# Edge layer: gathers also wait for TensorE's sums, and GpSimd writes a spare tile between gathers

## The edit

A quad's gathers also wait until `summed` shows that TensorE has summed the messages made from the rows that they replace. Behind each gather GpSimd writes zeros to a tile of 128x128 numbers that nothing reads (`pause`, one tile per unit of a turn), and a turn starts when the writes of the turn before are done. The count `summed` starts at 16 instead of 8, so the other waits on it are raised by 8 and mean what they did.

```diff
+            pause = sb(f"ae_pause_{tag}", [P, STEP, P], F32, c)
...
+            paused = ph.sem("ae_paused")
...
                     def gather(i, quads):
+                        eng.wait_ge(paused, i * STEP + STEP)
                         for q in range(quads):
                             eng.wait_ge(copied, i * (STEP // QUAD) + q + 1)
+                            eng.wait_ge(summed, i * STEP + (q * QUAD + QUAD))
                             eng.sem_inc(fed, 1)
                             for k in range(q * QUAD, (q + 1) * QUAD):
                                 eng.indirect_dma_start(out=ring[:, k, :], out_offset=None, in_=table,
                                                        in_offset=bass.IndirectOffsetOnAxis(ap=idx[:, k:k + 1], axis=0))\
                                     .then_inc(landed[k], 16)
-
+                                eng.memset(pause[:, k, :], 0.0).then_inc(paused, 1)
+
+                    eng.sem_inc(paused, STEP)
...
-                            eng.wait_ge(summed, i * STEP + (q * QUAD + QUAD))
+                            eng.wait_ge(summed, i * STEP + (q * QUAD + 3 * QUAD))
...
-                                    lambda u: eng.wait_ge(summed, i * STEP + (u | 1) + 1 + 2 * QUAD))
+                                    lambda u: eng.wait_ge(summed, i * STEP + (u | 1) + 1 + 4 * QUAD))
...
-                    eng.sem_inc(summed, 2 * QUAD)
+                    eng.sem_inc(summed, 4 * QUAD)
```

## The program it belongs to

```python
def _L2_gnn_ref(node_features, edge_index, edge_features, W, b, gamma, beta):
    source = edge_index[0]
    target = edge_index[1]
    msgs = jnp.concatenate([node_features[source], edge_features], axis=-1)
    msgs = jax.nn.silu(msgs @ W + b)
    out = jax.ops.segment_sum(msgs, target, num_segments=node_features.shape[0])
    ...
```

## The kernel as it stood

| | |
|---|---|
| median of 3 runs | 6808.95 us (6800.84 to 6812.13) |
| profiled execution: its time, its span | 6810.09 us, 6808.1 us |
| busy in the span: TensorE, VectorE, ScalarE, GpSimd | 5001.8, 4974.7, 3863.1, 4867.7 us |
| stretch 4516 to 5560 us, nearly all of the edge layer: the same | 944.32, 556.52, 723.44, 772.95 us |
| granted TensorE clock in that stretch | 0.89 of full speed |
| gathers of the layer | 808, 957 ns each by the median |

### Its profile

One profiled execution on the slowest core, in us unless ns is written; L12 is line 12 of the kernel. 1 busy time (PEld: TensorE's weight loads), 2 busy tenths in 40 slices (PEclk: granted clock), 3 DMA queues, 4 the chain that ended last, 5 costly groups with the idle time before them and its releaser, 6 DMA issues. The chain is left out here.

```text
span 6808.1 us, 132540 instructions
## 1 busy us (share of the span) xinstructions
PE 5001.8 (73%) x25128; PEld 3583.0 (53%) x25129; DVE 4974.7 (73%) x11551; ACT 3863.1 (57%) x9075; POOL 4867.7 (71%) x4954
## 2 busy tenths in 40 slices
PE   6563277777748777776888888769999974777775
PEld 5452155555525555554555555546666653555553
DVE  6665377777757777777999999865555566777777
ACT  2341267767727776762555555437667753666664
POOL 0577677777767777766888888767777765777774
PEclk5555589999969999998999999979899886999998
DMA  5222255555425555533777777534444433545453
GB/s 169 66 69 56 74 135 135 135 138 135 109 69 138 135 135 137 135 100 105 204 204 205 205 204 204 158 92 128 127 129 128 127 88 108 135 134 137 134 136 95
DMA packets 582368, 894.74 MB, mean 131 GB/s; under 512 B 308787, under 2 KB 359136, under 8 KB 581876
## 3 DMA queue, kind: packets, MB, share of 16 engines
q0 software_dynamic: 245984, 649.30, 35.0%
q1 hardware_dynamic: 335876, 218.84, 12.0%
q10 hardware_dynamic: 416, 25.60, 1.1%
HBM read 859.36 MB, written 59.47 MB: 135 GB/s over the span
## 5 line engine op out<-in xcount | busy, mean ns | idle before, releaser
L1516 POOL DMA_INDIRECT at_ring<-tab_s,at_idx x808 | 776.5, 961 | 278.4 <-issue 224.8
L2431 POOL DMA_INDIRECT ae_ring<-tab_a,ae_idx x808 | 773.1, 957 | 268.7 <-issue 243.3
L1516 POOL DMA_INDIRECT at_ring_0b<-tab_s,at_idx_0b x808 | 770.8, 954 | 255.1 <-issue 219.8
L1516 POOL DMA_INDIRECT at_ring_0a<-tab_s,at_idx_0a x808 | 768.2, 951 | 255.4 <-issue 216.2
L2019 POOL DMA_INDIRECT ad_ring<-tab_qv,ad_idx x808 | 769.4, 952 | 250.7 <-issue 212.2
L1694 PE MATMUL at_po_0a<-at_rows_0a,at_hot_0a 128*128 128x264 f32 x1616 | 464.9, 437 | 134.5 <-DVE acc L1565 55.2
L1694 PE MATMUL at_po_0b<-at_rows_0b,at_hot_0b 128*128 128x264 f32 x1616 | 461.9, 434 | 131.2 <-DVE acc L1565 54.1
L1694 PE MATMUL at_po<-at_rows,at_hot 128*128 128x260 f32 x1616 | 461.8, 435 | 78.4 <-DVE at_begin L111 29.0
L2213 PE MATMUL ad_pk<-node_a,ad_hr 128*128 x1616 | 403.9, 393 | 139.3 <-DVE ad_prod L2096 106.5
L2579 PE MATMUL ae_pM<-ae_we,ae_featT 64*128 64x256 f32 x1616 | 427.6, 407 | 95.2 <-DVE ae_pre L2539 95.2
L565 POOL DMA_INDIRECT recs_s<-rnk_recs_now,rnk_pos_now x294 | 287.9, 979 | 266.6 <-ACT rnk_before L540 177.3
(11 more groups left out here) (534 smaller groups left out, 13346.2 us busy)
## 6 DMA issues: line engine op xcount, KB each, us to landing
at_rr_0a<-relrow_d SPq DMA_DIRECT2D x102, 256.0 KB
at_rr_0b<-relrow_d SPq DMA_DIRECT2D x102, 256.0 KB
ad_rr<-relrow_d SPq DMA_DIRECT2D x102, 256.0 KB
at_rr<-relrow_s SPq DMA_DIRECT2D x102, 256.0 KB
ae_feat<-attr_pad SPq DMA_DIRECT2D x808, 32.0 KB
rnk_lrow<-lorow_f SPq DMA_DIRECT2D x98, 256.0 KB
attr_pad<-in_edge_attr_dram ACTq DMA_DIRECT2D x1, 25000.0 KB, 81.4
at_ring_0a<-tab_s,at_idx_0a POOLq DMA_INDIRECT x808
```

What stands on the lines that cost most here:

```text
L1516: eng.indirect_dma_start(out=ring[:, t.slot * STEP + u, :], out_offset=None, in_=table, in_offset=bass.IndirectOffsetOnAxis(ap=idx[:, t.sl ...
L2431: eng.indirect_dma_start(out=ring[:, k, :], out_offset=None, in_=table, in_offset=bass.IndirectOffsetOnAxis(ap=idx[:, k:k + 1], axis=0))\
```

## A guess before measuring

GpSimd's gathers, nearly without slack, were to bound the edge layer: 113 us of writes, less 16 of waits and some 10 of backlog, about 85, taken as 75 for overlap, giving 6884 us, range 6840 to 6915.

## Measured

The edit cost 1.4% of the run time.

The kernel takes 6905.11 us after the change (median of 6, 6902.32 to 6906.75) against 6810.54 us before (median of 6): the ratio is 1.0139, with a 95% interval of 1.0126 to 1.0152. So it is 1.4% slower, by 94.6 us between the medians; the two profiled executions are 86.8 us apart (6896.89 and 6810.09 us), which the interval also holds.

A forecast was written before the change was run, and what follows sets the result against it.

The forecast's parts named there:

- GpSimd paces the layer: Edge layer: 808 gathers in 1032.6 us have only some 16 us of waits, so added work makes GpSimd the slowest engine.
- wait for TensorE's sums: GpSimd's added wait should cost nothing: a turn has some 22 us, a quad's sums come some 10 us after its gathers.
- The cost of a write: Between gathers: a 128-column write takes about 0.24 us and adds about 0.14 us, 113 us over 808 gathers.
- overlap: Writes may overlap their neighbours a little, so the layer's cost was taken as 75 us instead of about 85.
- The wait at the head of a turn: GpSimd's wait for the writes of the turn before; the prediction's sum has no term for it.
- 16 for waits: GpSimd's 16 us of waits for ScalarE's indices go, since GpSimd becomes the slowest engine.
- The way to the other side: Write occupies only 0.15 us inside the 0.30 us gap between gathers; time stays 6810 us; within 0.2% given 0.11.

## Afterwards

### Why the prediction was right, and where its sum was off

The forecast was 6884 us, in a range of 6840 to 6915, slower with a chance of 0.85; measured were 6905 us. The direction and the cause were right. That the sum came so close was partly luck: it charged 46 us too much for the writes and left out 40 us of waits.

**The main cause.** GpSimd issued the layer's gathers nearly without slack already: 808 of them in 1032.6 us, with 1.26 us from one start to the next where nothing is waited for. The change puts a write of 0.218 us behind each gather and a wait at each head of a turn, and the gathers then take 1126.1 us, 93.5 more. Of these, 67 us are the writes (1.344 instead of 1.261 us from gather to gather, times 807), 40 us the 50 waits at heads of turns (a turn is 16 gathers; 0.80 us each), and some 14 us of waits for other engines went away. Narrowing each write from 128 columns to one, with everything else left, brought the time from 6905 to 6838 us. Moving the turn's wait to writes of one turn earlier, with all writes left, brought it to 6864 us.

**GpSimd paces the layer: right.** The forecast read that the gathers ran ahead of VectorE but could not run faster, so that any further work on GpSimd would make it the slowest engine. In the kernel after, VectorE waits 239.7 us for gathers to land, against no such wait before. VectorE's waits for TensorE's projection fell from 301.3 us to 186.4, so TensorE is not what slowed the layer, and VectorE's own addition takes 1221 ns in both kernels. That GpSimd's waits for ScalarE's indices fell from 25.4 us to 1.1 says less: with the wait for TensorE's sums as the only change they fell to 0.9 as well, and the time stayed.

**The cost of a write: mis-sized, 0.14 us forecast, 0.083 measured.** The forecast took 0.24 us for the write from two others of the trace, and a rule from a single operation of 2 us between gathers: an operation of length t adds t - 0.13 us, and 0.03 us more for a longer next gather. The write took 0.218 us; the 0.03 us that the next gather should take longer were 0.006 (0.963 for 0.957). So 808 writes cost 67 us where the sum had 113. The 10 us that the forecast took off for overlap were a guess in the right direction. The Trainium skill (Perfetto Trace Analysis, GPSIMD Engine Instruction) advises to time this engine's instructions by the spacing of starts and not by their reported spans; the trace agrees, since a span of 0.218 us added 0.083 us to the spacing.

**The wait at the head of a turn: left out of the sum.** The forecast priced the write and the wait for the sums, but put the wait for the turn's writes at nothing, without a reason. That wait asks for a write that was issued just before it. The next gather then starts 0.94 to 0.96 us behind the write's end, instead of 0.16. With the same number of writes, but each quad waiting for writes of one turn earlier, the long gaps were gone and the kernel took 6864 us. With only one write a turn and the wait for it, it took 6845 us, 0.49% above the kernel before: the wait needs no more than one fresh write. A price of nearly that size stood in the trace before. Where the gathers' indices came late, the next gather started well behind them, as the timeline of the kernel before shows:

```profile
5537.43 0.96 POOL L2431 DMA_INDIRECT ae_ring<-tab_a,ae_idx  x1 [0.30 <-issue]
...
5538.71 0.19 ACT L2467 ACTIVATE ae_idx<-oth_sb 128x4 uint32 x1
...
5539.70 0.95 POOL L2431 DMA_INDIRECT ae_ring<-tab_a,ae_idx  x1 [1.31 <-ACT ae_idx L2467]
```

ScalarE's copy ends at 5538.90 and the gather starts at 5539.70, 0.80 us later; GpSimd itself had been free since 5538.39. A wait that is met early costs nothing visible, and one that is met late costs its lateness and a restart: 0.80 us after ScalarE's copy, 0.94 to 0.96 us after GpSimd's own write. The Trainium skill (Advanced Engine Details and Errata, Sequencer Loop) says that other engine instructions can be read and queued while the sequencer executes a control instruction. No run here shows that queue; gaps of 0.16 us at the heads of turns, where the wait was for writes of one turn earlier, would fit it.

**The rest of the sum: right.** The wait for TensorE's sums was forecast to cost nothing; with that wait alone the kernel took 6813.9 us, a ratio of 1.0002 (0.9992 to 1.0011). It did hold GpSimd up, by up to 2.5 us at a time, but the lead of the gathers paid for that. The backlog behind the last gather was to give back some 10 us; it gave back 7.7. So the forecast added 113 us for the writes and took off 16 for waits, 10 for the backlog and 10 for overlap; the traces show 67 for the writes and 40 for the waits at heads of turns, less 14 for other waits and 8 for the backlog, some 86 us for the layer. The medians are 94.6 us apart; the 9 us between are not in the layer of the profiled executions, and lie within the spread of the executions (6804 to 6822 us for the kernel before).

**The way to the other side: half true.** The forecast feared that a write could vanish in the gap of 0.30 us that stands between two gathers. One of 0.12 us does: with writes of one column the gathers stayed 1.26 us apart. One of 0.218 us is too long for that, and its part beyond the gap is paid in full.

### What to carry to other kernels

On an engine that issues without slack, price a further instruction by how far it moves the next start, not by its reported length: part of it may fall into a gap that is there anyway. Look also at each wait that the change adds and ask how old the awaited event is: a wait for something long done was free here (with four waits a turn for writes of the turn before, gathers stayed as close as without a wait), a wait for the engine's own last instruction cost 0.80 us each time. If an engine must keep order with its own writes, let it wait for those of a round before.

### What the runs showed of the hardware that had not been expected

The gap between two gathers on GpSimd has a floor of about 0.30 us from end to start: a write of 0.117 us in it left the spacing of starts at 1.26 us (the idle part shrank from 0.30 to 0.19), and a write of 0.218 us moved it to 1.344. And when GpSimd is already standing in the wait, a gather starts 0.94 to 0.96 us behind the end of GpSimd's own write, if that is what it waits for, and 0.80 us behind the end of ScalarE's copy of the indices.
